# Attended tiles of a graph layer by 64-row halves of TensorE, with high and low parts side by side

## What was changed

Each attended tile becomes four matmuls of 64 rows: the stationary matrix `mixed` holds, for each of the tile's two batches, the high part of its probabilities in that batch's own 64 columns and the low part in the other 64. Each batch (`t`) has its own half of the rows and its own PSUM bank; the banks of the logits serve tiles 0 and 2. A bank's own half of partitions then holds the products of the high part and the other half those of the low part. VectorE adds the residual to the former in two halves, ScalarE copies the latter to `lows`, and GpSimd adds `lows`. The pairs come behind z's first and third block, the statistics behind all four residual adds, and normalising between v's third and fourth part on ScalarE. The last group of eight keeps the old form. SyncE asks for the turned x of later steps ahead of the store.

```diff
+        raw_banks = [raw_logits[:, 2 * k:2 * k + 2].rearrange("p r s n -> p (r s n)") for k in range(2)]
+        ATTENDED = (raw_banks, (attended[0][:], attended[1][:]), raw_banks, (attended[0][:], attended[1][:]))
+        own, other = [slice(t * N, (t + 1) * N) for t in range(TB)], [slice((1 - t) * N, (2 - t) * N) for t in range(TB)]
...
 # SyncE
+            for g in range(G - 1):
+                if g + 2 < G - 1:
+                    load_turned(g + 2)
+                if g + 2 < G:
+                    load_rows(g + 2)
                 sp.wait_ge(normalised, R * (g + 1))
-                sp.dma_start(out_rows[g], y[:, slot]).then_inc(stored[slot], 16)
+                sp.dma_start(out_rows[g], y[:, g % 2]).then_inc(stored[g % 2], 16)
...
 # TensorE
             def attend(g, r):
                 if r == 0:
                     pe.wait_ge(v_low, R * g + R)
                     pe.wait_ge(blocks_high, 2 * g + 2)
                     pe.wait_ge(blocks_low, 2 * g + 2)
-                if r >= 2:
-                    pe.wait_ge(residual_added, R * g + r - 1)
-                for s, t in ((HIGH, HIGH), (HIGH, LOW), (LOW, HIGH)):
-                    mm = nc.tensor.matmul(attended[r % 2][:], blocks[:, s, r, :], v[:, r, t, :],
-                                          start=(s == t), stop=(s == LOW))
+                    pe.wait_ge(main_added, TB * (R * g + R))
+                    pe.wait_ge(lows_kept, TB * (R * g + R))
+                elif r >= 2:
+                    pe.wait_ge(main_added, TB * (R * g + R + r - 1))
+                    pe.wait_ge(lows_kept, TB * (R * g + R + r - 1))
+                for s in (HIGH, LOW):
+                    for t in range(TB):
+                        mm = nc.tensor.matmul(ATTENDED[r][t], mixed[own[t], r, :], v[own[t], r, s, :],
+                                              start=(s == HIGH), stop=(s == LOW))
                 mm.then_inc(out_ready, 1)
...
-                    if not first and i in (1, 2):
-                        attend(g - 1, 2 * i - 2)
-                        attend(g - 1, 2 * i - 1)
+                    if not first and i in (0, 2):
+                        attend(g - 1, i)
+                        attend(g - 1, i + 1)
...
 # ScalarE
+            def keep_lows(g, r):
+                act.wait_ge(out_ready, R * g + r + 1)
+                for t in range(TB):
+                    nc.scalar.copy(lows[own[t], r, :], ATTENDED[r][t][other[t]]).then_inc(lows_kept, 1)
...
                     z_part(g, i)
-                    if not last and i in (1, 2):
-                        turn_high(halves_before(g + 1) + i - 1, i - 1, i - 1, xT[:, 1 - slot])
-                if not first:
-                    normalise(g - 1, 1 - slot)
-                    act.wait_ge(out_ready, R * g)
+                    if not last and i in (2, 3):
+                        turn_high(halves_before(g + 1) + i - 2, i - 2, i - 2, xT[:, 1 - slot])
+                    if not first and i in (0, 2):
+                        keep_lows(g - 1, i)
+                        keep_lows(g - 1, i + 1)
...
                 if last:
                     v_part(g, 1)
                     v_part(g, 2)
+                    normalise(g - 1, 1 - slot)
                     v_end_part(0)
                     v_end_part(1)
                 elif not first:
+                    v_part(g, 2)
+                    normalise(g - 1, 1 - slot)
                     v_part(g, 3)
...
 # VectorE
             def add_residual(g, slot, r):
                 dve.wait_ge(out_ready, R * g + r + 1)
-                nc.vector.tensor_tensor(y[:, slot, r, :], attended[r % 2][:], x_sb[:, slot, r, :],
-                                        ALU.add).then_inc(residual_added, 1)
+                for t in range(TB):
+                    nc.vector.tensor_tensor(y[own[t], slot, r, :], ATTENDED[r][t][own[t]], x_sb[own[t], slot, r, :],
+                                            ALU.add).then_inc(main_added, 1)
...
+                # z 0; add_residual 0, 1; z 1; turn half 0; z 2; add_residual 2, 3; z 3; turn half 1;
+                # take_stats 0 to 3; v 0; make_mask; aggregate; then the softmax as before
...
 # GpSimd
+            def add_lows(g, slot, r):
+                pool.wait_ge(main_added, TB * (R * g + R + r + 1))
+                pool.wait_ge(lows_kept, TB * (R * g + R + r + 1))
+                nc.gpsimd.tensor_tensor(y[:, slot, r, :], y[:, slot, r, :], lows[:, r, :],
+                                        ALU.add).then_inc(residual_added, 1)
```

More of the change, by code:

```diff
@@ L57, in gnn_layer @@
         blocks = sb("blocks", [P, 2, R, P], F32R)
+        mixed = sb("mixed", [P, R, P], F32R)
+        lows = sb("lows", [P, R, D])
         x_sb = sb("x_sb", [P, 2, R, D])
@@ L125, in gnn_layer @@
         out_ready = sem("out_ready")
+        main_added, lows_kept = sem("main_added"), sem("lows_kept")
         residual_added = sem("residual_added")
@@ L212, in _, with load_turned, load_rows @@
                                      adj_blocks[t, h, k]).then_inc(adj_loaded, 16)
-            def store(g, slot):
-                sp.wait_ge(normalised, R * (g + 1))
-                sp.dma_start(out_rows[g], y[:, slot]).then_inc(stored[slot], 16)
[L218 to L229, removed]
-                if not first:
-                    store(g - 1, 1 - slot)
-            steps(sp, step)
+            def load_turned(g):
+                if g == 0:
+                    sp.wait_ge(tile_turned, R)
+                else:
+                    sp.wait_ge(turned, halves_before(g) + 2)
+                load_quads(x_quads[:], x_cols[g + 1], x_quads_loaded)
+            def load_rows(g):
+                if g >= 2:
+                    sp.wait_ge(main_added, TB * R * g)
+                sp.dma_start(x_sb[:, g % 2], x_rows[g]).then_inc(x_loaded[g % 2], 16)
+            load_turned(0)
+            load_rows(0)
+            sp.wait_ge(w_low, H)
+            sp.wait_ge(w_low_pool, C - H)
+            load_rows(1)
+            load_turned(1)
+            for g in range(G - 1):
[3 more added lines that the diff above has]
+                    load_rows(g + 2)
+                sp.wait_ge(normalised, R * (g + 1))
+                sp.dma_start(out_rows[g], y[:, g % 2]).then_inc(stored[g % 2], 16)
             for r in range(R):
@@ L260, in v_tile, with logits_of @@
                               lambda c, s: w_split[:, c, s, :]).then_inc(v_ready, 1)
-            def logits_of(g, slot):
+            def logits_of(g, slot, first=False):
                 pe.wait_ge(z_low, C * g + C)
+                if not first:
+                    pe.wait_ge(main_added, TB * (R * g + 3))
+                    pe.wait_ge(lows_kept, TB * (R * g + 3))
                 for r in range(R):
@@ L286, in attend_end @@
                     pe.wait_ge(blocks_low, 2 * G)
+                    pe.wait_ge(main_added, TB * R * G)
+                    pe.wait_ge(lows_kept, TB * R * G)
                 for s, t in ((HIGH, HIGH), (HIGH, LOW), (LOW, HIGH)):
@@ L295, in attend @@
                     pe.wait_ge(v_low, R * g + R)
-                if r == 0:
                     pe.wait_ge(blocks_high, 2 * g + 2)
                     pe.wait_ge(blocks_low, 2 * g + 2)
-                if r >= 2:
-                    pe.wait_ge(residual_added, R * g + r - 1)
-                for s, t in ((HIGH, HIGH), (HIGH, LOW), (LOW, HIGH)):
-                    mm = nc.tensor.matmul(attended[r % 2][:], blocks[:, s, r, :], v[:, r, t, :],
-                                          start=(s == t), stop=(s == LOW))
+                    pe.wait_ge(main_added, TB * (R * g + R))
[7 more added lines that the diff above has]
+                                              start=(s == HIGH), stop=(s == LOW))
                 mm.then_inc(out_ready, 1)
@@ L370, in step @@
                     if r == 0:
-                        logits_of(g, slot)
+                        logits_of(g, slot, first)
                 if first:
@@ L470, in step @@
                     z_part(g, i)
-                    if not last and i in (1, 2):
-                        turn_high(halves_before(g + 1) + i - 1, i - 1, i - 1, xT[:, 1 - slot])
-                if not first:
-                    normalise(g - 1, 1 - slot)
-                    act.wait_ge(out_ready, R * g)
+                    if not last and i in (2, 3):
[3 more added lines that the diff above has]
+                        keep_lows(g - 1, i + 1)
+                if first:
+                    v_part(g, FIRST_TILES[3], 3)
+                else:
                     v_part(g, 0)
@@ L480, in step @@
                         v_part(g, 1)
-                else:
-                    v_part(g, FIRST_TILES[3], 3)
                 act.wait_ge(shifted, g + 1)
                 nc.scalar.activation(logits[:], logits[:], ACT.Exp).then_inc(exp_ready, 1)
-                if not first and not last:
-                    v_part(g, 2)
-                elif first:
+                if first:
                     act.wait_ge(blocks_cleared, 1)
```

(58 more changed lines are left out.)

## The computation

```python
# x (128, 64, 512), adj (128, 64, 64), weight, wq, wk (512, 512)
output = einsum('bni,io->bno', x, weight)
q, k = einsum('bni,io->bno', x, wq), einsum('bni,io->bno', x, wk)
alpha = einsum('bno,bmo->bnm', q, k)
alpha = softmax(maximum(alpha, 0) * (adj != 0), axis=1)
x = layernorm(x + einsum('bnm,bmo->bno', alpha, output))
```

## Where the time went without the edit

| what | value |
|---|---|
| median of 3 runs | 484.98 us (484.82 to 485.02) |
| profiled execution: time, span of its trace | 484.91 us, 482.9 us |
| granted TensorE clock over the span | 0.997 |
| PE matmul, PE weight load | 472.2 us (98%), 399.3 us (83%) |
| VectorE (DVE), ScalarE (ACT), GpSimd (POOL) | 300.9 us (62%), 182.1 us (38%), 104.6 us (22%) |
| chain that ended last | PE 94%: products 70%, logits 12%, attended 9% |
| one step, 246.98 to 275.22 us: PE, DVE, ACT, POOL busy | 28.24, 17.62, 10.76, 6.42 us |

### Profiler output for the unedited kernel

One profiled execution on the slowest core, in us unless ns is written; L12 is line 12 of the kernel. 1 busy time (PEld: TensorE's weight loads), 2 busy tenths in 40 slices (PEclk: granted clock), 3 DMA queues, 4 the chain that ended last, 5 costly groups with the idle time before them and its releaser, 6 DMA issues.

```text
span 482.9 us, 6645 instructions
## 1 busy us (share of the span) xinstructions
PE 472.2 (98%) x2335; PEld 399.3 (83%) x2335; DVE 300.9 (62%) x572; ACT 182.1 (38%) x291; POOL 104.6 (22%) x116
## 2 busy tenths in 40 slices
PE   7999999999999999999999999999999999999994
PEld 5888788888888888888888888888888888888884
DVE  4665856657565665756567575656757565675656
ACT  4433343333433334343433434343343434334142
POOL 1103230503113050311305031130503113050013
PEclk9999999999999999999999999999999999999998
DMA  9997119081451808145190814609082450905022
GB/s 208 229 182 189 64 50 213 0 221 41 124 137 50 211 0 192 69 125 135 38 222 0 204 57 116 145 37 223 0 185 76 118 143 25 235 0 174 0 89 87
DMA packets 70873, 55.70 MB, mean 115 GB/s; under 512 B 18640, under 2 KB 53456, under 8 KB 70864
## 3 DMA queue, kind: packets, MB, share of 16 engines
q1 hardware_dynamic: 70416, 55.19, 45.6%
q10 hardware_dynamic: 448, 0.39, 0.3%
HBM read 38.80 MB, written 16.78 MB: 115 GB/s over the span
## 4 chain that ended last, share of the span: by engine, by line
PE 94%; DVE 2%; DMA 1%; ACT 1%; SPq 1%; issue 1%; POOL 0%; POOLq 0%; DVEq 0%; ACTq 0%
PE product L250 70%; PE raw_logits L269 9%; PE attended L303 9%; PE raw_logits L271 3%; PE raw_logits L250 1%; PE attended L250 1%; DMA x_quads<-in_x 1%; SPq L159 0%; DVE zT L529 0%; PE attended L288 0%; SPq L163 0%; DVE blocks L647 0%; DVE logits L616 0%; DVE halfT L517 0%; DVE zT L551 0%
## 5 line engine op out<-in xcount | busy, mean ns | idle before, releaser
L250 PE MATMUL product<-w_split,xT 128*128 128x512 f32 (+1 forms) x780 | 182.1, 388 | 1.7 <-DVE xT L524 1.4
L250 PE MATMUL product<-xT,m_split 128*128 128x512 f32 x768 | 181.7, 389 | 0.0
L250 PEld LDWEIGHTS product<-w_split,xT 128*128 128x128 f32 x780 | 143.7, 188 | 31.7 <-DVE xT L524 1.8
L250 PEld LDWEIGHTS product<-xT,m_split 128*128 128x128 f32 x768 | 144.1, 188 | 29.9
L775 POOL TENSOR_TENSOR xT<-halfT,xT 128x1024 fp32r<-128x1024 f32 x30 | 72.1, 2405 | 301.4 <-ACT xT L400 301.4
L551 DVE TENSOR_TENSOR v<-product,v 128x512 fp32r<-128x512 f32 x63 | 43.4, 689 | 89.6 <-ACT v L428 89.1
L424 ACT CAST zT<-product 128x512 fp32r<-128x512 f32 x64 | 37.6, 589 | 134.2 <-PE product L250 134.1
L551 DVE TENSOR_TENSOR zT<-product,zT 128x512 fp32r<-128x512 f32 x64 | 43.6, 681 | 59.0 <-ACT zT L424 58.9
L435 ACT ACTIVATE y<-y,shift,rstd 128x512 f32<-128x512 f32 x63 | 46.5, 805 | 47.1 <-POOL shift L793 47.1
L428 ACT CAST v<-product 128x512 fp32r<-128x512 f32 x63 | 36.7, 584 | 67.3 <-PE product L250 67.3
L269 PE MATMUL raw_logits<-xT,zT 128*128 128x256 f32 x256 | 60.1, 332 | 0.1
(11 more groups left out here) (64 smaller groups left out, 183.0 us busy)
## 6 DMA issues: line engine op xcount, KB each, us to landing
x_sb<-in_x SPq DMA_DIRECT2D x16, 1024.0 KB, 8.7
x_quads<-in_x SPq DMA_DIRECT2D x60, 256.0 KB, 6.3
out<-y SPq DMA_DIRECT2D x15, 1024.0 KB, 5.4
adj_sb<-in_adj SPq DMA_DIRECT2D x8, 256.0 KB, 4.4
y<-in_L_gnn_wk SPq DMA_DIRECT2D x16, 64.0 KB, 4.2
y<-in_L_gnn_wq SPq DMA_DIRECT2D x2, 512.0 KB, 5.1
out<-y SPq DMA_DIRECT2D x4, 256.0 KB, 2.0
x_sb<-in_L_gnn_weight SPq DMA_DIRECT2D x6, 128.0 KB, 4.4
```

The lines of the kernel that those rows point to most:

```text
L250: mm = nc.tensor.matmul(bank, stationary(c, s), moving(c, t), start=(c == 0 and s == t), stop=(c == C - 1 and s == LOW))
```

## Measured

New time over old: 1.0225, so slower.

The changed kernel takes 495.37 us (median of 4, 494.51 to 497.83) against 485.0 us: a ratio of 1.0225, 95% interval 1.0209 to 1.0242. It is slower by 2.2%, where 481.4 us was forecast. The profiled execution took 494.51 us, with a span of 492.8 us.

What follows compares the result with a forecast made beforehand. The prediction took TensorE, 98% busy, to bound the kernel: 485.0 - 13.6 (fewer slots) + 3.6 (changes of shape) + 5.6 (new stall) + 0.8 (last step) = 481.4 us, range 474 to 490.

Steps and rivals of the forecast that it cites:

- the price of the changes of shape: TensorE, three of four changes between 128-row and 64-row matmuls per step: 45 at 0.08 us, 3.6 us back.
- the count of all steps as alike: Loop steps: the new stall of 0.4 us before the first attended pair was counted 14 times, 5.6 us.
- Two slots of TensorE instead of three per tile: Attended tiles on TensorE: if the 64-row halves stream side by side, 60 x 0.227 = 13.6 us less.
- The bound of 0.16 us: TensorE at a change of shape: emptying the array costs up to 0.16 us, from 390 ns against a 227 slot.
- A new stall of 0.4 us per step from v's late fourth part: First attended pair: could start at 11.0 us, but v's fourth part ends near 11.4; 14 times, 5.6 us.
- VectorE and ScalarE both have room: Per step of 28 us, VectorE gets 2.7 us and ScalarE 4.7 us more; both have room, but order matters.
- The last step loses 0.8 us to normalising: Last step, with normalising ahead of its ending: loses about 0.8 us.
- The strongest way to slower: Array empties fully (7.2 us) and v's fourth part is awaited 0.7 us per step (9.8 us): 489.2 us; slower 0.32.

## Review

### Why the prediction was wrong

The changed kernel took 495.4 us instead of 485.0, where 481.4 us was forecast. The main cause of the loss is where the attended pairs stand among z's four blocks (z is x times the query and key weights; v, which the pairs also need, is x times the third weight). Moved from behind z's second block to behind its first, the first pair meets waits that were over, or nearly over, behind two blocks: in step 1, which became 4.5 us longer, and in each of 13 loop steps, which became 0.42 us longer, 5.5 us in all. With the pairs put back behind the second and third block, and all else of the change kept, the kernel took 485.9 us.

Two steps of the forecast's sum failed: the price of the changes of shape (3.6 us in the sum, 14 us measured), so that the forecast gain was not there, and the count of all steps as alike, so that step 1's 4.5 us were missing. The first is the larger part of the 14.0 us between 481.4 and 495.4 us. The halves were to take off 10.0 us net (13.6 less 3.6); they took off 2.0 us at their new place, where the kernel with three whole matmuls per tile (it leaves out that a tile's two batches are kept apart) took 497.4 us, and nothing at the old place. Point by point:

- *Two slots of TensorE instead of three per tile, 13.6 us less.* The halves do run side by side: eight matmuls of 64 rows hold the queue for 1.13 us where six of 128 rows held it for 1.36 us. The Trainium skill (TensorEngine Tiling (Array Packing), Key Properties) says that tiles work in parallel, and the trace agrees: in a pair without a wait the matmuls of the two halves start within 0.01 us of each other.
- *3.6 us back for changes of shape (45 at 0.08 us).* This is the term that was mis-sized, and the larger of the two steps that failed. With no wait in the way, a step with two pairs of halves takes 28.27 us against 28.24 us with whole matmuls. A pair costs 1.375 us with its neighbours' delays; its four slots alone, measured with two whole matmuls per tile, 0.91 us. The difference of 0.47 us is two changes of shape, 0.23 us each, and 60 of them cost 14 us (60 x 0.23): all of the gain. The bound of 0.16 us, a matmul's duration less its slot, was no bound, since the engine pays at both ends: the last matmul of the old shape is followed after about 0.32 us and the first of the new one after 0.34 us, where a slot is 0.227 us. The same section of the Trainium skill says that changing the mode drains TensorE; the trace agrees in that each change costs time, 0.23 us.
- *A new stall of 0.4 us per step from v's late fourth part.* The size was right, 0.39 us (z's first block is followed after 3.22 us in the loop and after 2.83 us in the last step, where the wait doesn't show), but by luck, as the reason was mostly another. v's part came 2.77 us into the step, not 3.1, and z's first block lasts 2.72 us, so v was late by 0.05 us and not by 0.4 us. But TensorE's queue stands at the wait for v, with four more waits behind it that had long been met; each takes 0.1 us once v is there. With the same waits in another order, v's last, the attended tile followed v after 0.15 us instead of 0.45 us, the step became 0.30 us shorter, and the kernel took 490.6 us.
- *The sum took 14 steps as alike.* This is the other step that failed. Step 1 differs: its probabilities come from the first group's softmax, which runs later against TensorE than in the loop. The row of the attended matmuls before showed an idle of 0.5 us that the probabilities ended, and the trace has it in step 1 alone; it said that the pair had no room to move forward there. One block of z earlier is 2.7 us, and TensorE idled 3.5 us. It then ran at a mean granted clock of 0.57 for 4 us, and 24 matmuls took 7.27 us instead of 5.66.
- *VectorE and ScalarE both have room.* At the new place they don't have enough for the forecast gain. With two whole matmuls per tile there, which is the forecast's count of slots without a change of shape, the kernel took 486.1 us and not 13.6 us less than before: TensorE waited for v in each of 13 loop steps (6.3 us in all), and the chain that ended last ran through VectorE (31%) and ScalarE (24%) as well as TensorE (30%).
- *The last step loses 0.8 us to normalising.* It lost 0.2 us.
- *The strongest way to slower, 489.2 us*, had the changes of shape at 0.16 us and the loop's stall at 0.7 us, and no step 1; with the range's end at 490 us it left the measured time out.

What stays open: how much of the 4.5 us of step 1 is idle and how much clock was read from the trace alone (3.8 us more around z's first block, 1.6 us more for the 24 matmuls behind it, less 0.9 us that step 1 of the kernel before lost itself). No kernel was run that moves the pair in step 1 only, and none with two whole matmuls per tile at the old place, which would tell whether the 13.6 us can be had there.

### What to carry to other kernels

Before work is moved forward in a software pipeline, look up its smallest slack over all steps, the first one too: an idle time of one occurrence in the costliest groups marks a place without any. Smaller matmul shapes pay at each change: here a change cost 0.23 us, two of them as much as the two slots that a pair of tiles saved, so (an estimate from these numbers, not run) only runs longer than a pair of tiles would gain. Where several waits stand ahead of one instruction, the one that ends last belongs at the end; here that gave back 0.30 us per step.

### What the runs showed of the hardware

- A change between matmuls of 128 and 64 rows cost TensorE about 0.23 us, or one slot of a 512-column matmul (0.227 us): half of the 0.47 us between a pair of halves with its neighbours' delays (1.375 us) and its four slots as whole matmuls (0.91 us).
- Waits that had already been met took about 0.1 us each in TensorE's queue when they stood behind one that blocked (256.4, 256.5, 256.6 and 256.7 us), and delayed the next matmul by 0.45 us from the end of what was waited for. In the last step, where the queue had passed the other four waits by 454.6 us and met v's last, the attended tile followed v's part after about 0.05 us (457.05 to 457.11 us).
- An idle of 3.5 us was followed by a stretch of 4 us at a mean granted clock of 0.57, while one of 1.0 us, in the kernel with the pairs put back, left it at 1.00.
